# Gated slots with products of 64x64 and 32x64 blocks only, two token tiles per step, and new orders of all engines

## The edit

- A: 32x64 blocks (one head, one chunk) instead of 128x128 tiles against a zero-padded q; two steps per sequence (by pair of heads, all four tiles) instead of four.
- L, pt, B, o and their VectorE and ScalarE steps: two token tiles per step instead of one; the products inside a chunk are 64x64 blocks, each written to its own quarter of the array.
- The carried states become block-diagonal (`state_k` [128, 7, 256], `state` [128, 7, 2, 96]), filled by ScalarE and VectorE into areas that GpSimd zeroed; one product then serves all heads (L) or a pair of heads (o). The copies `q_own` and `p_own` go away; p is transposed into `p_t` in one ScalarE step.
- G is one 512-wide product instead of two of 256; U's blocks are issued in another order.
- The orders of all engines but SyncE, and the PSUM banks, are new for all four layers.

```diff
-            pool.memset(q_own[n][:, :, :, :], 0.0).then_inc(zeros_ready, 1)
-            if n == 0:
-                pool.memset(p_own[:, :, :, :, :], 0.0).then_inc(zeros_ready, 1)
+            pool.memset(state[n][:, :, :, HK:COLS], 0.0)
+            pool.memset(state_k[n][:, :, :], 0.0).then_inc(zeros_ready, 1)
...
-        if name == "qs":
-            for h in range(H):
-                rows = slice(h * HK, (h + 1) * HK)
-                pool.tensor_tensor(q_own[g % 2][rows, :, h, :], q_t[rows, :].rearrange("p (j t) -> p j t", j=TILES),
-                                   c.zero[rows, :].unsqueeze(2).broadcast_to([HK, TILES, P]), ALU.add)\
...
         if name == "H":
-            take(state_k[g % 2][:, :, :], ps()[:, 0:(CHUNKS - 1) * M].rearrange("p (i m) -> p i m", m=M), scale=QSCALE)
+            for h in range(H):
+                rows = slice(h * HK, (h + 1) * HK)
+                take(state_k[g % 2][rows, :, h * M:(h + 1) * M],
+                     ps()[rows, 0:(CHUNKS - 1) * M].rearrange("p (i m) -> p i m", m=M), scale=QSCALE, inc=(h == H - 1))
...
         if name == "pt":
-            for i in range(2):
-                rows = slice(i * M, (i + 1) * M)
-                take(p_own[rows, n, :, i, :], ps()[rows, 0:SLOTS].rearrange("p (a t) -> p a t", a=PAIRS), inc=(i == 1))
+            take(p_t[:, 2 * n:2 * n + 2, :, :], ps().rearrange("p (j a t) -> p j a t", j=BOTH, a=PAIRS))
...
         if name == "A":
-            done(pe.matmul(claim(), k_t[g % 2][:, tok], q_own[g % 2][:, n, :, :], start=True, stop=True))
+            ps = claim(pair=True)
+            for j in range(TILES):
+                for i in range(PER_TILE):
+                    at = slice(j * P + CH * i, j * P + CH * i + CH)
+                    for e in range(2):
+                        rows = slice((2 * n + e) * HK, (2 * n + e + 1) * HK)
+                        mm = pe.matmul(ps[CH * i:CH * i + CH, e, j * CH:(j + 1) * CH], k_t[g % 2][rows, at],
+                                       q_t[g % 2][rows, at], start=True, stop=True)
...
         if name == "L":
-            for h in range(H):
-                mm = pe.matmul(ps[:, h * M:(h + 1) * M], a_sb[:, n % 2, h, :], write[g % 2][:, n, h * M:(h + 1) * M],
-                               start=(h == 0), stop=False, skip_group_check=True)
+            for two in range(BOTH):
+                j = BOTH * n + two
+                for h in range(H):
+                    for i in range(PER_TILE):
+                        rows = slice(CH * i, CH * i + CH)
+                        mm = pe.matmul(ps[rows, two * SLOTS + h * M:two * SLOTS + (h + 1) * M], a_sb[rows, h // 2, h % 2, j, :],
+                                       write[g % 2][rows, j, h * M:(h + 1) * M],
+                                       start=(two == 0 and h == 0), stop=False, skip_group_check=True)
...
-                for h in range(H):
-                    mm = pe.matmul(ps[CH * i:CH * i + CH, h * M:(h + 1) * M],
-                                   q_own[g % 2][:, n, h, CH * i:CH * i + CH], state_k[g % 2][:, ch - 1, :],
-                                   start=False, stop=(h == H - 1), skip_group_check=True)
+                    mm = pe.matmul(ps[CH * i:CH * i + CH, two * SLOTS:(two + 1) * SLOTS],
+                                   q_t[g % 2][:, ch * CH:(ch + 1) * CH], state_k[g % 2][:, ch - 1, :],
+                                   start=False, stop=(two == 1), skip_group_check=True)
...
         if name == "B":
-            for a in range(PAIRS):
-                mm = pe.matmul(ps[:, 2 * a * P:2 * (a + 1) * P], write_t[g % 2][:, n, a, :],
-                               p_own[:, n, a, :, :], start=True, stop=True)
+            for at in range(BOTH * PAIRS):
+                j, a = BOTH * n + at // PAIRS, at % PAIRS
+                for ch in range(PER_TILE):
+                    tokens = slice(CH * ch, CH * ch + CH)
+                    for i in range(2):
+                        rows = slice(M * i, M * i + M)
+                        mm = pe.matmul(ps[tokens, i, at * CH:(at + 1) * CH], write_t[g % 2][rows, j, a, tokens],
+                                       p_t[rows, j, a, tokens], start=True, stop=True)
...
         if name == "o":
-            for h in range(H):
-                mm = pe.matmul(ps[:, n % 2 * D + h * HK:n % 2 * D + (h + 1) * HK], b_sb[:, n % 2, h, :],
-                               kv[g % 2][:, n, 1, h * HK:(h + 1) * HK],
+                    for i in range(PER_TILE):
+                        rows = slice(CH * i, CH * i + CH)
+                        mm = pe.matmul(ps[rows, two * D + h * HK:two * D + (h + 1) * HK], b_sb[rows, n % 2, own, two * PAIRS + a, :],
+                                       kv[g % 2][rows, j, 1, h * HK:(h + 1) * HK],
...
-                    mm = pe.matmul(ps[CH * i:CH * i + CH, col:col + HK], p_own[:, n, a, own, CH * i:CH * i + CH],
-                                   state[g % 2][:, ch, a, HK:2 * HK],
-                                   start=False, stop=(h == H - 1), skip_group_check=True)
+                        mm = pe.matmul(ps[CH * i:CH * i + CH, two * D + a * 2 * HK:two * D + (a + 1) * 2 * HK],
+                                       p_t[:, j, a, CH * i:CH * i + CH], state[g % 2][:, ch - 1, a, HK:COLS],
+                                       start=False, stop=(two == 1), skip_group_check=True)
...
+            decayed(slice(0, P), 0, slice(0, HK))
+            for i in range(2):
+                decayed(slice(M * i, M * i + M), HK + HK * i, slice(HK, 2 * HK))
```

More of the change, by code:

```diff
@@ L1162, in gated_slots @@
     NORM = 8.0
+    BOTH = 2
+    COLS = 3 * HK
     assert M == 64 and HK == 32 and PAIRS == 2 and PER_TILE == 2
@@ L1180, in gated_slots @@
             c.first_half_bytes = c.early_area.used
-    q_own, k_t, kv, keep, write, write_t, state, state_k = (halves[n] for n in (
-        "q_own", "k_t", "kv", "keep", "write", "write_t", "state", "state_k"))
+    q_t, k_t, kv, keep, write, write_t, state, state_k = (halves[n] for n in (
+        "q_t", "k_t", "kv", "keep", "write", "write_t", "state", "state_k"))
     w_q, w_k, w_o = sb("w_q", [P, D]), sb("w_k", [P, D]), sb("w_o", [P, D])
@@ L1389, in tensor @@
             ps = claim()
-            for a in range(2):
-                mm = pe.matmul(ps[:, a * SLOTS:(a + 1) * SLOTS], sum_from_mid[:, :], gate_log[:, 2 * n + a, :],
-                               start=True, stop=True)
-            done(mm)
+            done(pe.matmul(ps, sum_from_mid[:, :], gate_log[:, 2 * n:2 * n + 2, :], start=True, stop=True))
         if name == "D":
@@ L1408, in tensor @@
             ps = claim(pair=True)
-            for ch in range(CHUNKS - 1):
-                j, rows = ch // 2, slice(CH * (ch % 2), CH * (ch % 2) + CH)
-                for h in range(H):
-                    a, i = h // 2, h % 2
-                    col = j * P + a * 2 * HK
-                    end = h * M + (M if ch > 0 or h > 0 else 2 * M)
-                    mm = pe.matmul(ps[i * M:i * M + end - h * M, ch % 2, col:col + 2 * HK],
-                                   write[g % 2][rows, j, h * M:end],
-                                   kv[g % 2][rows, j, :, h * HK:(h + 1) * HK], start=True, stop=True)
+            for j in range(TILES):
+                for a in range(PAIRS):
+                    for i in range(2):
+                        for ch in range(2 * j, min(2 * j + 2, CHUNKS - 1)):
+                            h, rows = 2 * a + i, slice(CH * (ch % 2), CH * (ch % 2) + CH)
+                            col = j * P + a * 2 * HK
+                            end = h * M + (M if ch > 0 or h > 0 else 2 * M)
+                            mm = pe.matmul(ps[i * M:i * M + end - h * M, ch % 2, col:col + 2 * HK],
+                                           write[g % 2][rows, j, h * M:end],
+                                           kv[g % 2][rows, j, :, h * HK:(h + 1) * HK], start=True, stop=True)
             done(mm)
         if name == "H":
-            pe.wait_ge(state_ready, g + 1)
+            pe.wait_ge(state_ready, 3 * g + 1)
             ps = claim()
@@ L1466, in tensor @@
         if name == "B":
-            pe.wait_ge(taken["pt"], TILES * g + n + 1)
-            pe.wait_ge(taken["st"], 2 * g + n // 2 + 1)
-            ps = claim()
-            for a in range(PAIRS):
-                mm = pe.matmul(ps[:, 2 * a * P:2 * (a + 1) * P], write_t[g % 2][:, n, a, :],
-                               p_own[:, n, a, :, :], start=True, stop=True)
+            pe.wait_ge(taken["pt"], 2 * g + n + 1)
+            pe.wait_ge(taken["st"], 2 * g + n + 1)
+            ps = claim(pair=True)
@@ L1473, in tensor @@
             done(mm)
         if name == "o":
-            pe.wait_ge(taken["B"], TILES * g + n + 1)
-            if n % 2 == 0:
-                c.banks.claim(pe, "g", "o", n, g, taken["o"], 2 * g + n // 2 + 1)
-            ps = c.banks.at("g", "o", n // 2 * 2, g)
-            for h in range(H):
```

(44 more changed lines are left out.)

270 lines of the change are left out of this document (133 added, 137 removed).

## The computation

```
q, k = swish(x @ Wq), swish(x @ Wk)          # 4 heads of 32
v    = x @ Wv
f    = log_sigmoid(x @ Wf) / 8               # 4 heads of 64 slots
s    = 1 - exp(f)
for each token t:                            # per head
    hk = hk * exp(f_t) + outer(k_t, s_t)     # [32, 64]
    p  = softmax((q_t * scale) @ hk)         # [64]
    hv = hv * exp(f_t) + outer(s_t, v_t)     # [64, 32]
    o_t = p @ hv
o = o * rsqrt(mean(o*o) + eps) * g_norm_w
return o.reshape(b, t, 128) @ Wo
```

## The kernel as it stood

| | before |
|---|---|
| time, median of 2 runs | 341.87 us (341.7 to 342.03) |
| the profiled execution's own time | 344.64 us |
| its span on the slowest core (core 1) | 342.4 us |
| spans of the eight cores | 333.8 to 342.4 us |
| TensorE matmul busy | 295.4 us (86%), 1826 instructions |
| TensorE weight loads busy | 161.3 us (47%), 1826 |
| VectorE busy | 246.5 us (72%), 634 |
| ScalarE busy | 170.8 us (50%), 266 |
| GpSimd busy | 109.0 us (32%), 115 |
| chain that ended last, by engine | PE 46%, DVE 16%, DMA 13%, POOL 9%, issue 7%, ACT 5% |

### Profiler output for the unedited kernel

How to read it: one execution, slowest core, us unless ns; L and a number is a source line. 1 busy time by engine, 2 the same in 40 slices (tenths; PEclk the granted TensorE clock), 3 DMA queues, 4 the chain that set the end, 5 groups by cost and what they waited for, 6 DMA issues and landing times.

```text
span 342.4 us, 5375 instructions; the slowest of 8 cores (333.8 to 342.4 us)
## 1 busy us (share of the span) xinstructions
PE 295.4 (86%) x1826; PEld 161.3 (47%) x1826; DVE 246.5 (72%) x634; ACT 170.8 (50%) x266; POOL 109.0 (32%) x115
## 2 busy tenths in 40 slices
PE   4879999999998998799886985899689999998370
PEld 1455788888843665535352561324133233434250
DVE  5626968799579489765454999899699679633664
ACT  1478363133047646167471414666095695994240
POOL 2537700212216545626561752151101101310211
PEclk9989999999899999879996996999999999999756
DMA  5200065100000000000430220033031000000011
GB/s 127 52 13 3 7 121 131 49 0 3 0 0 2 2 0 2 0 1 0 123 91 18 70 72 1 1 106 105 26 85 60 1 5 4 4 2 0 0 31 31
DMA packets 15306, 11.54 MB, mean 34 GB/s; under 512 B 5610, under 2 KB 14653, under 8 KB 14704
## 3 DMA queue, kind: packets, MB, share of 16 engines
q1 hardware_dynamic: 15280, 11.21, 12.3%
HBM read 8.93 MB, written 2.20 MB: 32 GB/s over the span
## 4 chain that ended last, share of the span: by engine, by line
PE 46%; DVE 16%; DMA 13%; POOL 9%; issue 7%; ACT 5%; SPq 3%; POOLq 0%; DVEq 0%; ACTq 0%
DMA sa_k_rows<-parts_scratch 10%; PE psum L1040 7%; PE psum L1054 6%; POOL me_weighed L618 4%; PE psum L690 4%; PE psum L1024 3%; PE psum L1471 3%; DVE sa_maxima L1110 2%; PE psum L1447 2%; PE psum L1481 2%; DVE me_both L778 2%; PE psum L1456 2%; PE psum L293 2%; PE psum L1491 2%; DMA parts_scratch<-sa_parts 2%
## 5 line engine op out<-in xcount | busy, mean ns | idle before, releaser
L1110 DVE TENSOR_REDUCE sa_maxima<-psum 128x1 f32<-128x512 f32 x128 | 79.6, 679 | 15.5 <-PE psum L1024 15.3
L984 ACT ACTIVATE sa_probs<-psum 128x1024 f32<-128x1024 f32 x64 | 61.3, 1028 | 29.6 <-PE psum L1040 29.5
L690 PE MATMUL psum<-me_xn_t,weights_up 128*128 128x512 f32 (+1 forms) x104 | 55.0, 647 | 1.6 <-DVE me_both L778 1.6
L618 POOL TENSOR_TENSOR me_weighed<-me_both,me_w_sb 128x512 f32<-128x512 f32 (+1 forms) x26 | 35.5, 1364 | 37.2 <-ACT me_w_sb L651 25.8
L1024 PE MATMUL psum<-sa_k_rows,sa_q_rows 125*128 125x512 bf16 x128 | 39.2, 392 | 7.8 <-DMA sa_k_rows<-parts_scratch 7.6
L1040 PE MATMUL psum<-sa_q_rows,sa_k_rows 128*128 128x512 bf16 x128 | 38.2, 400 | 5.3 <-DMA sa_q_rows<-max_scratch 3.2
L786 DVE SCALAR_TENSOR_TENSOR me_hidden<-me_tanh,me_weighed 128x512 f32<-128x512 f32 (+1 forms) x26 | 21.3, 836 | 13.8 <-issue 7.4
L1054 PE MATMUL psum<-sa_probs,sa_v_one 128*32 128x512 f32 x256 | 31.2, 599 | 0.0
L710 PE MATMUL psum<-weights_down,me_hidden 128*128 128x128 f32 (+1 forms) x208 | 27.3, 280 | 2.1 <-DVE me_hidden L786 1.9
L690 PEld LDWEIGHTS psum<-me_xn_t,weights_up 128*128 128x128 f32 (+1 forms) x104 | 18.4, 198 | 21.3 <-issue 15.3
L710 PEld LDWEIGHTS psum<-weights_down,me_hidden 128*128 128x128 f32 (+1 forms) x208 | 25.1, 191 | 6.8 <-DVE me_hidden L786 3.3
(11 more groups left out here) (256 smaller groups left out, 486.2 us busy)
## 6 DMA issues: line engine op xcount, KB each, us to landing
sa_q_rows<-parts_scratch SPq DMA_DIRECT2D x12, 192.0 KB
sa_k_rows<-parts_scratch SPq DMA_DIRECT2D x12, 192.0 KB
parts_scratch<-sa_parts SPq DMA_DIRECT2D x4, 384.0 KB, 2.7
weights_up<-in_L_ffn_w SPq DMA_DIRECT2D x2, 704.0 KB
weights_down<-in_L_ffn_w SPq DMA_DIRECT2D x1, 704.0 KB
x_res<-in_L_attn_x SPq DMA_DIRECT2D x2, 256.0 KB, 3.7
out<-x_res SPq DMA_DIRECT2D x2, 256.0 KB, 2.3
weights_bias_qk<-in_L_attn_b_qkv SPq DMA_DIRECT2D x16, 0.1 KB, 1.8
```

What stands on the lines that cost most here:

```text
L618: pool.tensor_tensor(weighed[rows, at % WEIGHED, :], both[rows, at % BOTHS, :], w_sb[rows, at % COPIES, :], ALU.mult).then_inc(weighed_rea ...
L690: pe.matmul(ps[0:size[n], :], up[k][:, n * P:n * P + size[n]], xn_t[:, g % 2, :], start=True, stop=True)\
L984: act.activation(probs[:, unit % UNITS, n % 4, :, :], c.banks.pair_at("s", "b", n, g), ACT.Exp)\
L1110: dve.tensor_reduce(maxima[:, g % 2, n:n + 1], c.banks.at("s", "a", n, g), AX.X, ALU.max)\
```

## Measured

The edit saved 6.4% of the run time.

| | before | after |
|---|---|---|
| time, median (range) | 344.0 us (341.7 to 347.49, 10 runs) | 322.22 us (320.86 to 333.72, 11 runs) |
| ratio, with its 95% interval | 1 | 0.9364 (0.9328 to 0.94) |
| span of the profiled execution, slowest core | 342.4 us | 319.4 us |
| TensorE busy, idle | 295.4, 47.0 us | 269.5, 49.9 us |

The two medians are of the runs that stood beside each other; before alone had 341.87 us. The span falls by 23.0 us. TensorE's busy time falls by 25.9 us, and its idle time grows by 2.9.

What follows compares the result with a forecast made beforehand. TensorE was taken to bound the gated slots; its work there falls from 48 to some 23 us, the mixture begins 12 to 15 us earlier, and later layers keep nearly all of that: 328 us, range 320 to 336.

Steps and rivals of the forecast that it cites:

- TensorE's own saving: Gated slots, both sequences: products of steps A, L, B and o fall from 48 us to some 23 us, about 25 us less.
- TensorE sets the end of the slots: Gated slots, first quarter of the span: TensorE sets the pace, busy for 19.97 of 20 us from 40 to 60 us.
- The mixture begins 12 to 15 us earlier: Mixture after the gated slots: its first input, made at 87.6 us before, was expected 12 to 15 us earlier.
- An earlier start is passed on nearly whole: Layers after the slots: mostly bound by TensorE or one chain through it, so they keep nearly all of an earlier start.
- The new later orders: Layers after the slots: no gain priced; new orders of attention named only as a risk of meeting its transfers badly.
- The strongest way to the other side: Blocks do not overlap, four k state copies lengthen the chain, attention's new orders meet transfers badly: about 345 us.

## Looking back

### Why the prediction was right in the number and half wrong in the reason

The gain of 22 us has two causes of similar size, and only one was forecast. The new orders of the later layers, put on the old slots, took 10.2 us off the time (335.3 us against 345.5). The new slots, with the new later orders behind them, took off another 13.1 us (335.3 to 322.2). The two come to a little over 22 us because the kernel before stood at 345.5 us beside the first of these and at 344.0 us beside the changed kernel.

- **TensorE's own saving: right.** The forecast took 48 us of products in the steps A, L, B and o and made 23 us of them; measured were 48.6 and 22.5 us. Single terms were off and cancelled: the state products of L took 4.5 us for 28 records, not 8 us for 30, since pairs that write different halves of the array overlap (161 ns for a record of 256 columns; before, one of 256 columns with full weights took 272 ns). The 128 inner records of L and o took 42 and 35 ns each, not 27, and those of A and B 22 and 20.
- **TensorE sets the end of the slots: right before, not the whole of it once its work is shorter.** The products are needed: with 24.6 us of them put back, the changed kernel takes 335.2 instead of 322.2 us, and the slots end 13.1 us later. But they don't suffice. The small products alone, in the old order and with the old narrow steps, took 344.9 us against 345.6 for the kernel before: VectorE still had 33 us of work in a stretch that had been 40.8 us long, and the granted clock fell to 0.78 later in the slots. With VectorE's old amount of work the changed kernel takes 328.4 us; TensorE's clock fell in that run too, so its 6.2 us are not VectorE's alone. Together, small products, wider and cheaper VectorE steps and a new slot order end the slots 9.2 us earlier (103.1 to 93.9 us, medians of the cores).
- **The mixture begins 12 to 15 us earlier: a miss.** Its first input came 10.3 us earlier on the profiled cores and 8.7 us by the medians of the eight. The saving of 25 us was cut down too little: VectorE, busy for 17.6 of the 20 us from 60 to 80 us, was by then the fullest engine.
- **An earlier start is passed on nearly whole: right with the new later orders, open with the old ones.** With the new later orders behind both, the new slots end some 13 us earlier than the old ones (106.8 to 93.9), attention ends as much earlier (309.5 to 296.6), and the time falls by 13.1 us. New slots followed by the old later orders ended the slots 8.9 us earlier than before, attention 4.7 us earlier, and took 338.0 us instead of 345.6. But that kernel has a wait of 5.1 us in the first mixture, where its two instruction lists were joined and a product wants a PSUM bank that is still full; neither whole order has it, and it may be most of the 4.4 us that are lost.
- **The new later orders: missed.** The forecast named them only as a risk, in attention, and priced no gain. Put alone on the old slots, they took the kernel to 335.3 us, ratio 0.969 (0.9645 to 0.9734), which is 10 of the 22 us. The time from the end of the slots to the end of attention is 202 to 203 us in each kernel that has them to the end, against 214.8 before. Two places show it. In attention, VectorE waited 15.3 us for products ahead of its 128 maxima before, and 5.3 to 5.5 us with the new orders, with either slots. In the first mixture, the stretch from the end of the slots to the end of that mixture falls from 42.3 to 37.0 us after the change, with TensorE busy for 36.9 of 37.0 us; on the old slots it takes 38.3 us, but it starts 3.7 us later and ends no earlier than before (145.1 us against 145.5).
- **The strongest way to the other side** (blocks that do not overlap, longer copies, transfers met badly) did not happen as a whole: the blocks overlap, and TensorE's wait for the keys' transfer fell from 7.6 to 2.1 us. The k states of the two sequences did cost ScalarE eight copies of 536 ns instead of two of 544, some 3.2 us more, and the slots still ended earlier.

That the time fell inside the range although 10 us were left out of the sum is luck. The forecast took 14 us off (341.9 to 328), all of it by way of the slots, and nothing for the orders; measured were 22 us, of which the orders alone gave 10. Had the change left the later orders as they were, its measured parts (22 less 10 us, off 344.0) would have put it near 332 us, an estimate, also inside the range.

The Trainium skill, page "TensorEngine Tiling (Array Packing)", section "PSUM Bottleneck", warns that once packing has sped TensorE up, emptying PSUM may become the limit. This trace agrees: VectorE, which masks and scales these products, went from 15.5 to 17.0 us of the 20 us from 40 to 60 us, and TensorE fell to 12.9 of 20 in the stretch after.

What stays open: whether the small products alone would gain at a full clock without idle products beside them; how much the wider VectorE steps and how much the new order inside the slots gave, which no run separates; whether the old later orders, without the joint, would pass the earlier start on; and which moves in the new later orders carry their 10 us.

### What to carry to other kernels

Where one engine is full, read how full the next one is in the same stretch: its work is where the saving stops, and both have to shrink together. When a change comes with new instruction orders, price the orders by themselves, by putting them on the old code; here they were nearly half of the gain. Measure a gain at milestones, not only at the end. And when a test kernel is joined from two orders, look for a stall at the joint before the loss is put down to either order: here one wait of 5.1 us there was as large as the whole loss of 4.4 us.

### What the runs showed of the hardware

- Taking work from TensorE can cost it its clock. With half the slots' products left out, the granted clock was 0.50 from 60 to 70 us (1.2 GHz), where the fuller kernel had 1.00, and no time was gained. In the 20 us ahead of that TensorE was busy for 17.5 us, against 20.0 in the fuller kernel. With the small products in the old order the clock was 0.78 from 79 to 102 us, and with idle products in the waits it was 1.00 again. The Trainium skill, page "TensorE: Matmul & The Clock Gate", section "Part 1: The HAM clock gate", ties the gate to how busy the engine has been recently, and this trace agrees.
- Small products of float32 overlapped when neighbours lay on different parts of the array: 20 to 22 ns for a record of 64x64 or 32x64 weights with 64 columns, in A and B, whose neighbours write two banks; a record of 128x128 weights with 64 columns took 131 ns before. Inner L, of the same size as B, writes all into one bank and took 42 ns; it also has its blocks in two quarters of the array in turn and not in four, and the two were not separated. The Trainium skill, page "TensorE: Matmul & The Clock Gate", section "Part 3: Packing small matmuls", says that tiles in different places of the array run at the same time; the 20 to 22 ns agree.
- Two bfloat16 products of 512 columns in front of a wait count as 0.6 us of busy time (16.8 us for 56 products), but the product behind them started 0.43 us after the first of the two. Busy time of a lone pair overstates what it takes from the engine.
- A GpSimd memset beside VectorE's work can slow it: four normalisations of 128x128 took 2.83 us while two memsets of 64x2048 ran (1.80 and 1.83 us), and 1.11 us without them.
